# Self-attention projections of a decoder layer: normalisation and turning of the next rows placed among the products, paired row tiles for queries and keys, biases added when PSUM is emptied

### Which function is being tuned?

```python
def _layernorm(x, axis=-1, eps=1e-05):
    m = jnp.mean(x, axis=axis, keepdims=True)
    v = jnp.var(x, axis=axis, keepdims=True)
    return (x - m) / jnp.sqrt(v + eps)

def _L0_attn_ref(x, Wq, bq, Wk, bk, Wv, bv, Wf, bf):
    B, S, D = x.shape              # 4, 1024, 512
    d = D // 16
    q = x @ Wq + bq
    k = x @ Wk + bk
    v = x @ Wv + bv
    q = q.reshape(B * NUM_HEAD, -1, d)   # rows are regrouped, no transpose: one head is 64 rows of x
    k = k.reshape(B * NUM_HEAD, -1, d)
    v = v.reshape(B * NUM_HEAD, -1, d)
    ...

x = x + _L0_attn_ref(_layernorm(x, axis=-1), Wq, bq, Wk, bk, Wv, bv, Wf, bf)
x = x + _L0_xattn_ref(_layernorm(x, axis=-1), ...)
x = x + _L0_ffn_ref(_layernorm(x, axis=-1), ...)
```

### Which lines change?

- Queries and keys: x's transposed rows of both tiles lie side by side in one tile xT, and one product streams 256 columns (two row tiles) through a block of weights, instead of 128 columns twice.
- Values: still 64 columns of weights and 256 columns streamed, but the two halves of PSUM's partitions ("odd") are now the innermost loop and alternate from product to product.
- Biases: the products of a bias row with ones are gone (in each turn of the loop 16 for q and k and 8 for v, two records each). ScalarE adds q's bias by an activation with a bias per partition, which takes 16 smaller instructions for each tile (32x128) instead of 4 copies (32x512); VectorE adds those of k and v by tensor_tensor with a broadcast operand.
- Order: rows of pair j+1 are loaded and normalised at the head of turn j, and TensorE turns them between the q and the k products of pair j. ScalarE copies them to xT once the v products of pair j are done, since xT has one buffer. There are separate semaphores for q, k and v, so q is taken out of PSUM while k is formed. The last pair is a copy of the loop's body behind the loop.
- Set-up: seven loads of constants become fourteen, eight of them bias columns of 128 single elements.

```diff
-        xt, xn, xT = ([sb(f"s_{n}{x}", [128, D]) for x in range(2)] for n in ("xt", "xn", "xT"))
+        xt, xn = ([sb(f"s_{n}{x}", [128, D]) for x in range(2)] for n in ("xt", "xn"))
+        xT = sb("s_xT", [128, KT, 2, 128])
...
-        out_ps = {n: [ps(f"s_{n}ps{x}", [128, 512]) for x in range(2)] for n in "qkv"}
+        qk_ps = {n: ps(f"s_{n}ps", [128, 4, 2, 128]) for n in "qk"}
+        v_ps = [ps(f"s_vps{x}", [128, 2, 256]) for x in range(2)]
...
+        def pairs(eng, step):
+            with eng.Fori(0, PAIRS - 1) as j:
+                step(j, True)
+            step(PAIRS - 1, False)
...
         def _(sp):
+            def load(j):
+                for x in range(2):
+                    sp.wait_ge(s_xn[x], j + 1)
+                    sp.dma_start(xt[x][:, :], row_tile(x_rows, j, x)).then_inc(s_x[x], 16)
+
+            def step(j, more):
+                if more:
+                    load(j + 1)
+                for x in range(2):
+                    sp.wait_ge(s_xn[x], j + 2)
+                    sp.dma_start(row_tile(xn_rows, j, x), xn[x][:, :]).then_inc(s_xnout[x], 16)
...
         def _(dve):
-                for x in range(2):
-                    dve.wait_ge(s_mm[x], j + 2)
+
+            def step(j, more):
+                if more:
+                    normalise(j + 1)
+                dve.wait_ge(s_mmk, j + 1)
+                for x in range(2):
                     dve.wait_ge(s_outk[x], 16 * (j + 1))
                     for c4 in range(4):
-                        ins = nc.vector.tensor_copy(
+                        rows = slice(c4 * DH, (c4 + 1) * DH)
+                        ins = nc.vector.tensor_tensor(
                             qk_sb["k"][x][:, :, :, :].rearrange("d h (o c) r -> d o c h r", c=4)[:, :, c4],
-                            out_ps["k"][x][c4 * DH:(c4 + 1) * DH, :].rearrange("p (o h r) -> p o h r", h=2, r=64))
+                            qk_ps["k"][rows, :, x, :].rearrange("p o (h r) -> p o h r", h=2),
+                            bias["k"][rows, :].unsqueeze(2).unsqueeze(3).to_broadcast([DH, 4, 2, 64]), ALU.add)
                     ins.then_inc(s_evk[x], 1)
+                for x in range(2):
+                    dve.wait_ge(s_mmv, 2 * j + x + 1)
                     dve.wait_ge(s_outv[x], 16 * (j + 1))
-                    nc.vector.tensor_copy(v_sb[x][:, :, :], out_ps["v"][x][:, :].rearrange("p (h n) -> p h n", h=2))\
-                        .then_inc(s_evv[x], 1)
+                    nc.vector.tensor_tensor(v_sb[x][:, :, :], v_ps[x][:, :, :], bias_v[:, :].unsqueeze(1).to_broadcast([128, 2, 256]),
+                                            ALU.add).then_inc(s_evv[x], 1)
...
         def _(act):
+            def keep(j, behind):
                 for x in range(2):
                     act.wait_ge(s_turn[x], j + 2)
-                    act.wait_ge(s_mm[x], j + 1)
-                    nc.scalar.copy(xT[x][:, :], turn_ps[x][:, :, :].rearrange("p k r -> p (k r)")).then_inc(s_xT[x], 1)
-                for x in range(2):
-                    act.wait_ge(s_mm[x], j + 2)
+                    if behind:
+                        act.wait_ge(s_mmv, 2 * j)
+                    nc.scalar.copy(xT[:, :, x, :], turn_ps[x][:, :, :]).then_inc(s_xT, 1)
+
+            def step(j, more):
+                if more:
+                    root(j + 1)
+                act.wait_ge(s_mmq, j + 1)
+                for x in range(2):
                     act.wait_ge(s_outq[x], 16 * (j + 1))
                     for c4 in range(4):
-                        ins = nc.scalar.copy(
-                            qk_sb["q"][x][:, :, :, :].rearrange("d h (o c) r -> d o c h r", c=4)[:, :, c4],
-                            out_ps["q"][x][c4 * DH:(c4 + 1) * DH, :].rearrange("p (o h r) -> p o h r", h=2, r=64))
+                        rows = slice(c4 * DH, (c4 + 1) * DH)
+                        for o in range(4):
+                            ins = nc.scalar.activation(
+                                qk_sb["q"][x][:, :, 4 * o + c4, :], qk_ps["q"][rows, o, x, :].rearrange("p (h r) -> p h r", h=2),
+                                ACT.Identity, bias=bias["q"][rows, o:o + 1])
                     ins.then_inc(s_evq[x], 1)
+                if more:
+                    keep(j + 1, True)
...
         def _(pe):
+            def features(n, j, s_ev, s_mm):
+                for x in range(2):
+                    pe.wait_ge(s_ev[x], j + 1)
+                for o in range(4):
+                    for k in range(KT):
+                        mm = nc.tensor.matmul(qk_ps[n][:, o, :, :].rearrange("p x r -> p (x r)"), w[n][:, k, o * 128:(o + 1) * 128],
+                                              xT[:, k, :, :].rearrange("p x r -> p (x r)"), start=(k == 0), stop=(k == KT - 1))
+                mm.then_inc(s_mm, 1)
+
+            def step(j, more):
+                pe.wait_ge(s_xT, 2 * j + 2)
+                features("q", j, s_evq, s_mmq)
+                if more:
+                    turn(j + 1, True)
+                features("k", j, s_evk, s_mmk)
+                for x in range(2):
                     pe.wait_ge(s_evv[x], j + 1)
                     for h in range(2):
-                        for odd in range(2):
-
-                            dst = out_ps["v"][x][odd * 64:(odd + 1) * 64, h * 256:(h + 1) * 256]
-                            for k in range(KT):
-                                nc.tensor.matmul(dst, xT[x][:, k * 128 + h * 64:k * 128 + (h + 1) * 64],
-                                                 w["v"][:, k, odd * 256:(odd + 1) * 256], start=(k == 0), stop=False)
-                            mm = nc.tensor.matmul(dst, ones[:, 0:64], brow["v"][:, odd * 256:(odd + 1) * 256],
-                                                  start=False, stop=True)
-                    mm.then_inc(s_mm[x], 1)
+                        for k in range(KT):
+                            for odd in range(2):
+                                mm = nc.tensor.matmul(v_ps[x][odd * 64:(odd + 1) * 64, h, :], xT[:, k, x, h * 64:(h + 1) * 64],
+                                                      w["v"][:, k, odd * 256:(odd + 1) * 256], start=(k == 0), stop=(k == KT - 1))
+                    mm.then_inc(s_mmv, 1)
```

More of the change, by code:

```diff
@@ L221, in build_self_projections @@
         w = {n: sb(f"s_w{n}", [128, KT, D]) for n in "qkv"}
-        brow = {n: sb(f"s_b{n}", [1, D]) for n in "qkv"}
-        ones = sb("s_ones", [1, 128])
+        bias = {n: sb(f"s_b{n}", [128, 4]) for n in "qk"}
+        bias_v = sb("s_bv", [128, 256])
         ident = sb("s_ident", [128, 128])
-        xt, xn, xT = ([sb(f"s_{n}{x}", [128, D]) for x in range(2)] for n in ("xt", "xn", "xT"))
+        xt, xn = ([sb(f"s_{n}{x}", [128, D]) for x in range(2)] for n in ("xt", "xn"))
+        xT = sb("s_xT", [128, KT, 2, 128])
         qk_sb = {n: [sb(f"s_{n}sb{x}", [DH, 2, HEADS, 64]) for x in range(2)] for n in "qk"}
@@ L228, in build_self_projections @@
         turn_ps = [ps(f"s_turn{x}", [128, KT, 128]) for x in range(2)]
-        out_ps = {n: [ps(f"s_{n}ps{x}", [128, 512]) for x in range(2)] for n in "qkv"}
-        s_w, s_ones = sem("s_wload"), sem("s_ones")
-        s_xn, s_turn, s_xT, s_mm, s_evq, s_evk, s_evv = (
-            slots(sem, f"s_s{n}") for n in ("xn", "turn", "xT", "mm", "evq", "evk", "evv"))
+        qk_ps = {n: ps(f"s_{n}ps", [128, 4, 2, 128]) for n in "qk"}
+        v_ps = [ps(f"s_vps{x}", [128, 2, 256]) for x in range(2)]
+        s_w, s_xT, s_mmq, s_mmk, s_mmv = (sem(f"s_{n}") for n in ("wload", "sxT", "smmq", "smmk", "smmv"))
+        s_xn, s_turn, s_evq, s_evk, s_evv = (slots(sem, f"s_s{n}") for n in ("xn", "turn", "evq", "evk", "evv"))
         s_x, s_xnout, s_outq, s_outk, s_outv = (dma_slots(sem, f"s_s{n}") for n in ("x", "xnout", "outq", "outk", "outv"))
@@ L235, in build_self_projections @@
         block = open_block(nc, ctx, sems)
+        PAIRS = ROW_TILES // 2
+        def pairs(eng, step):
+            with eng.Fori(0, PAIRS - 1) as j:
+                step(j, True)
+            step(PAIRS - 1, False)
         @block.sync
         def _(sp):
+            def load(j):
[8 more added lines that the diff above has]
+                    sp.dma_start(row_tile(xn_rows, j, x), xn[x][:, :]).then_inc(s_xnout[x], 16)
+                for n, dst, s_ev, s_out in (("q", q_heads, s_evq, s_outq), ("k", k_heads, s_evk, s_outk)):
+                    for x in range(2):
+                        sp.wait_ge(s_ev[x], j + 2)
+                        sp.dma_start(dst[bass.ds(4 * j + 2 * x, 2)].rearrange("h d t -> d h t"),
+                                     qk_sb[n][x][:, :, :, :].rearrange("d h c r -> d h (c r)")).then_inc(s_out[x], 16)
+                for x in range(2):
+                    sp.wait_ge(s_evv[x], j + 2)
+                    sp.dma_start(v_heads[bass.ds(4 * j + 2 * x, 2)].rearrange("h p c d -> p h (c d)"), v_sb[x][:, :, :])\
+                        .then_inc(s_outv[x], 16)
+            load(0)
```

(65 more changed lines are left out.)

### Where does the old version spend its time?

How to read it: one execution, slowest core, us unless ns; L and a number is a source line. 1 busy time by engine, 2 the same in 40 slices (tenths; PEclk the granted TensorE clock), 3 DMA queues, 4 the chain that set the end, 5 groups by cost and what they waited for, 6 DMA issues and landing times. The chain is left out here.

```text
span 13201.0 us, 173537 instructions
## 1 busy us (share of the span) xinstructions
PE 11335.0 (86%) x55926; PEld 7807.5 (59%) x55926; DVE 7586.9 (57%) x13652; ACT 4382.8 (33%) x7378; POOL 6592.4 (50%) x5384
## 2 busy tenths in 40 slices
PE   8777999986689888889888889888889888889746
PEld 3555333334457667667667667777767667667522
DVE  0111444432267777777777777777777777777543
ACT  0111233321134434344444344444344444344210
POOL 0000000000067777777777777777777777777400
PEclk9888999997789999999999999999999999999766
DMA  3211222221111111111111111111111111111123
GB/s 77 53 45 45 75 76 75 77 68 64 57 46 39 43 43 43 43 42 39 44 44 43 43 41 39 44 44 43 43 41 39 44 44 43 44 41 39 42 69 106
DMA packets 1054791, 669.06 MB, mean 51 GB/s; under 512 B 804355, under 2 KB 846083, under 8 KB 1054739
## 3 DMA queue, kind: packets, MB, share of 16 engines
q1 hardware_dynamic: 981010, 659.99, 17.6%
q10 hardware_dynamic: 73728, 8.42, 0.4%
HBM read 482.28 MB, written 185.60 MB: 51 GB/s over the span
## 5 line engine op out<-in xcount | busy, mean ns | idle before, releaser
L932 PE MATMUL c_pickps<-c_table,c_hot 128*128 128x112 f32 x16384 | 3345.7, 377 | 304.2 <-DMA c_table<-t_tables 298.7
L932 PEld LDWEIGHTS c_pickps<-c_table,c_hot 128*128 128x128 f32 x16384 | 3211.2, 231 | 524.7 <-issue 517.6
L1314 POOL TENSOR_TENSOR c_total<-c_total,c_over 128x384 f32<-128x384 f32 (+3 forms) x3584 | 3360.1, 938 | 288.6 <-POOL c_total L1314 0.4
L1193 DVE COPY_PREDICATED c_pickps<-c_upper,c_pickps 128x256 f32<-128x256 uint32 (+1 forms) x1024 | 799.0, 826 | 2115.6 <-PE c_pickps L932 2115.6
L1281 POOL IOTA c_digitrow<- 1x128 f32 x1 | 0.3, 255 | 3613.5 <-POOLq L66 3613.5
L1314 POOL TENSOR_TENSOR c_total<-c_total,c_middle 128x1024 f32<-128x1024 f32 x512 | 1201.2, 2346 | 958.5 <-DVE c_middle L1207 958.3
L1067 ACT ACTIVATE c_over<-c_place,c_thresholds 128x384 f32<-128x384 f32 (+3 forms) x3584 | 1590.0, 526 | 0.0
L1216 DVE TENSOR_TENSOR c_over<-c_over,c_pickps 128x384 f32<-128x384 f32 (+3 forms) x3584 | 1441.8, 450 | 0.0
L1293 POOL TENSOR_TENSOR c_place<-c_place 128x512 f32<-128x512 f32 x768 | 975.9, 1271 | 748.7 <-ACT c_place L1055 707.2
L903 PE MATMUL c_gateps<-c_qa,c_ka 128*128 128x512 f32 x2048 | 1109.0, 623 | 125.3 <-ACT c_place L1050 124.7
L1050 ACT ACTIVATE c_place<-c_gateps 128x512 f32<-128x512 f32 x1024 | 611.4, 597 | 1777.7 <-PE c_gateps L903 1777.5
(11 more groups left out here) (211 smaller groups left out, 12926.9 us busy)
## 6 DMA issues: line engine op xcount, KB each, us to landing
c_digits<-t_digits SPq DMA_DIRECT2D x512, 256.0 KB
t_tables<-c_tablesb SPq DMA_DIRECT2D x256, 256.0 KB, 3.9
c_table<-t_tables SPq DMA_DIRECT2D x1024, 56.0 KB, 2.3
a_q<-t_qa SPq DMA_DIRECT2D x64, 512.0 KB
a_k<-t_ka SPq DMA_DIRECT2D x64, 512.0 KB
c_kb<-t_kb SPq DMA_DIRECT2D x256, 128.0 KB, 2.3
a_q<-t_qa SPq DMA_DIRECT2D x128, 128.0 KB, 2.4
a_k<-t_ka SPq DMA_DIRECT2D x128, 128.0 KB, 2.5
```

What stands on the lines that cost most here:

```text
L932: mm = nc.tensor.matmul(pick_ps[:, h // 4, 0:WIDTH, r * 8:(r + 1) * 8], hot[t % 2][:, h, :], table[s][:, :, :, t * 16 + h].rearrange("p l ...
L1193: ins = nc.vector.copy_predicated(pick_ps[:, :, at:at + width, :], far.unsqueeze(2).to_broadcast([128, 4, width, 32]), pick_ps[:, :, at + ...
L1314: nc.gpsimd.tensor_tensor(a, a, b, ALU.add).then_inc(s_add, 1)
```

### How fast was the old version?

| | before |
|---|---|
| median of 3 runs | 13230.84 us (13199.0 to 13237.3) |
| the profiled execution's own time | 13202.82 us |
| span of the trace | 13201.0 us |
| mean granted TensorE clock | 0.916 of full speed |
| stretch of the projections in the trace | about 373 to 1307 us |
| TensorE busy in that stretch | 739.45 of 935 us |
| VectorE, ScalarE busy in that stretch | 162.47 us, 118.29 us |
| granted clock in that stretch | 0.89 |
| DMA engines busy in that stretch | 0.18 |

### What was expected?

TensorE and a gap in series bound the stage. Terms of 16 + 8 + 2 + 2 + 1 = 29 us a turn against 58, over 16 turns, less some 10 us, save 455 us: 12775 us, range 12700 to 12895.

### What happened to the run time?

The edit saved 4.4% of the run time.

| | before | after |
|---|---|---|
| median | 13234.07 us (4 runs, 13199.0 to 13261.14) | 12650.76 us (4 runs, 12641.01 to 12651.6) |
| after / before | | 0.9559, 95% interval 0.9536 to 0.9582 |
| span of the trace | 13201.0 us | 12649.9 us |
| first product of the self-attention that follows | 1336.0 us | 789.4 us |
| granted clock, whole span | 0.916 | 0.92 |

What follows compares the result with a forecast made beforehand.

Steps and rivals of the forecast that it cites:

- The gap of 12 us: Between turns, 12.0 us idle while PSUM is emptied and next rows stored, loaded and normalised; to shrink to copies and a short wait.
- ScalarE's small activations: In each new turn, 32 activations at an estimated 0.3 us each were to fit beside k and v.
- q and k: Query and key products of a turn: 64 records of 256 columns at about 0.234 us, 15 to 16 us.
- v: Value products of a turn: 15 us without the bias, 8 us with alternating halves overlapping in 64 records.
- turning: TensorE's turning of the next rows in each turn was to add 2 us.
- copies to xT: Copies of the turned rows to xT still wait for v in each turn, about 2 us.
- further wait at the turning: Loading and normalising need about 9 us from v's end, just hidden; a wait of about 1 us was held likely.
- A further 10 us: Taken off the stage's 464 us saving for more constant loads and the first pair, some 10 us.
- What the bias products were said to cost: In the old turn, q or k groups take 1.50 us with bias against 1.09; v's 2.44 against 1.87.
- run 15: No run label but a verb: v's products were forecast to take 15 us a turn without the bias.
- The fallback: If v's halves don't overlap, 7 us a turn come back and the time is 12890 us.
- The way to no gain: TensorE at half clock throughout the denser loop: products 52 us, turn 57 us, time near 13220 us; within 0.3% given 0.02.

### Why the size was missed: the new turn was priced from rows that one-row products and a low clock had stretched

**The measured outcome and its main cause.** The change makes the kernel 583 us faster (ratio 0.9559, 0.9536 to 0.9582), and 546.6 us of the 551 us between the traces lie in the projections, whose turn fell from 58.0 to 23.35 us. The largest part is the removal of 24 one-row bias products a turn. With these alone taken out of the old kernel (which then lacks the biases), its time fell from 13200.36 to 12890.06 us, and its stage by 302.6 us, 18.9 us a turn. The second part is taking up the next rows among the products: put back behind v, it made the changed kernel's stage 163.1 us longer. Alternating the halves of v gives 21.0 us and pairing the row tiles 8.5 us, each by undoing it alone. These are 495 of 546.6 us, the first measured on the old kernel and the others on the new one. The other 51 us weren't undone on their own. TensorE's waits account for them: with the next rows behind v but q and k emptied beside products, it waited 138.6 us for the next rows and their loading and 13.6 us for the copies to xT, together 152.2 us against 203.0 us in the old kernel, 51 us less. That this is the emptying of q and k beside products is argued from the waits and not shown by a run.

**Direction and gap, right.** It was forecast faster, by TensorE's products and the gap in series with them. The gap of 12 us did shrink to the copy to xT, loading and normalising were hidden beneath q (ready 0.68 us before they were wanted), and ScalarE's small activations stayed off the path (0.28 us each against an estimated 0.3).

**The size, wrong: 455 us forecast at 12775 us, 12650.76 us measured, below the range given.** The forecast turn was 29 us, the measured one is 23.35 us; 5.65 us in 16 turns are 90 us. Every term of the new turn was sized too large. For q and k and for turning, 3.1 of these 5.65 us, the rows used had the old kernel's one-row products or its low clock in them:

| term of a turn | forecast | measured |
|---|---|---|
| q and k | 16 us | 14.0 us |
| v | 8 us | 7.1 us |
| turning | 2 us | 0.87 us |
| copies to xT | 2 us | 1.4 us |
| further wait at the turning | 1 us | 0 us |

- q and k: 0.234 us a record was the mean of eight in a v group of the old kernel. The second starts 0.267 us behind the first, and the bias product 0.309 us behind the last; in steady stream the distance is 0.216 us. The measured 7.0 us for 32 records are 0.218 us each.
- Turning: the old row of 1.97 us ran wholly at a granted clock of 0.50, 1.2 GHz, to which the gap had let it fall. At a granted 1.00 the same row is 1.04 us long, and the next products start 0.87 us behind it. With the gap brought back, the granted clock was 0.60 in the gap and the turning, and 0.73 in q; turning took 1.97 us again and q 9.56 us instead of 6.98. In the old kernel the low clock came to 1.0 us of turning and some 0.6 us in the first q group (2.10 us to the next group instead of 1.50), and the forecast carried the slow turning over into the new turn.
- v: the pace was taken from the self-attention's alternating records of 512 columns, 0.25 us each; two alternating records of 256 columns take 0.216 us together.
- The copies: both follow v at once, 1.07 us together. The further wait was held likely though loading and normalising were said to be just hidden, and they were.
- A further 10 us were set aside for constant loads and the first pair. The first q product started at 387.46 us against 386.82 us before, 0.6 us later. The stage still gained 7.8 us less than sixteen times 34.65 us, mostly because the old gap stands only fifteen times between its turns. So that term was near its size by luck.

The 124 us between forecast and measured median are 92 us of the stage (546.6 against 455) and 32 us that stand outside it; 28 of these are the distance from the median to the profiled execution of before.

**What the bias products were said to cost.** The forecast read 1.50 against 1.09 us for a group of q or k and 2.44 against 1.87 us for one of v, 11.2 us a turn. Without them the groups take 0.92 and 1.16 us, so they cost 19.5 us by the groups, 18.9 us by the stage. Around a bias pair of q the records start 0.205, 0.213, 0.200 and 0.214 us apart instead of 0.112, so the neighbours' rows carry part of the cost. This reading didn't enter the forecast time, which has no bias products in the new turn, but it hid what removing them is worth. That the height is what costs was shown in two ways. The same bias products over 128 rows, 127 of them zero, left a q group at ten records of 0.112 us, and the kernel fell from 13216.81 to 13007.49 us. One-row products gathered behind each tile's others (where they overwrite q, k and v) took 0.125 us a record, 0.112 us in steady stream, and the kernel took 13024.2 us. A page states a rule that bears on it: the Trainium skill, page "TensorEngine Tiling (Array Packing)", section "Key Properties", says that a change of tiling mode, not of the tile alone, drains TensorE. The two runs agree with it if a product of one row counts as another mode than one of 128 rows, which they don't show apart: around a bias pair, a change and the change back, four distances between records grew by about 0.1 us each. From k to v in the changed kernel, where 128 columns of weights become 64, the first record comes 0.309 us behind the last of k and the next of its half 0.266 us behind it, instead of 0.216.

**The halves of v.** The forecast held that v would run 15 us without its bias products and 8 us because the halves alternate. The overlap was right, the reason for it was not, and that the term came near its 7.1 us is luck in that part. With the halves in the outer loop again, v took 8.4 us, since the other half's group starts behind the fifth record of this one and streams beside it. So alternation is worth 1.24 us a turn, and the rest of v's gain, from 19.5 to 8.4 us a turn, comes with the end of the bias products between the groups. The Trainium skill, page "TensorEngine Tiling (Array Packing)", section "Key Properties", says that different tiles can load weights and multiply in parallel; the trace agrees, as records of the two halves start 6 ns apart.

**The fallback.** 12890 us was given for halves that don't overlap. It didn't come into play: even in the old order of loops the changed kernel took 12666.45 us. The way to no gain, a clock at 1.2 GHz throughout the denser loop, went the other way: the granted clock rose from 0.91 over a turn to 1.00.

### What carries over to other kernels?

Where one-row products (a bias row with ones) stand between products of 128 rows, price them by the distance from the last undisturbed record to the next one, not by their own row. Then add the bias when PSUM is emptied, or, if that isn't possible, pad the product to 128 rows with zeros: that alone gave 190.6 us of the stage here against 302.6 us for no bias product at all. When a change fills a gap, take durations for the new schedule only from records in steady stream at full granted clock, and count what the clock gives back beside the gap itself.

### What did the runs show of the hardware?

- At a granted clock of 1.00 a float32 record of 128 columns starts 0.112 us behind its like (0.213 us at 0.50), one of 256 columns 0.216 us, so streaming twice the columns through a block of weights saved only 0.5 us a turn.
- A change between one-row and 128-row products stretches the starts around a bias pair from 0.112 to 0.200 to 0.214 us, and ahead of and behind v's one-row pair to 0.309 and 0.304 us. One-row records behind each other start 0.112 us apart, like those of 128 rows.
- Products of 64 weight columns that write the two halves of PSUM's partitions overlap even if four products (eight records) of one half are issued ahead of the other's: the second group began at the first one's fifth record, so records start in another order than the program's. A one-row product between the groups prevents it, a product of 128 rows doesn't.
- In the gathered one-row products the clock fell to 1.2 GHz 2.56 us behind their start, without any gap of TensorE, and the next q had a granted clock of 0.54. What made it fall stays open.
